# Dealing POOL's gathers out between its weight work in a routed mixture-of-experts kernel

**Profile.** How to read it: one execution, slowest core, us unless ns; L and a number is a source line. 1 busy time by engine, 2 the same in 40 slices (tenths; PEclk the granted TensorE clock), 3 DMA queues, 4 the chain that set the end, 5 groups by cost and what they waited for, 6 DMA issues and landing times.

```text
span 213.2 us, 3870 instructions
## 1 busy us (share of the span) xinstructions
PE 196.2 (92%) x1209; PEld 172.1 (81%) x1209; DVE 106.0 (50%) x306; ACT 82.7 (39%) x224; POOL 134.6 (63%) x118
## 2 busy tenths in 40 slices
PE   8699998999999944599999999999999999999992
PEld 6378996888988742589898899889888898889872
DVE  0677997954444210425443445435566544444484
ACT  2565673489432110223333233223333234324470
POOL 8200006499898778999999999999233474114700
PEclk9999999999999975599999999999999999999999
DMA  6998221999980336326436445400502211100725
GB/s 145 410 375 311 97 98 52 341 308 362 346 344 28 101 104 93 50 98 200 149 121 196 153 126 171 149 28 25 197 27 75 52 48 54 49 28 25 279 118 198
DMA packets 14402, 32.66 MB, mean 153 GB/s; under 512 B 2384, under 2 KB 7632, under 8 KB 14256
## 3 DMA queue, kind: packets, MB, share of 16 engines
q1 hardware_dynamic: 10704, 25.17, 34.8%
q0 software_dynamic: 2128, 5.64, 9.5%
q10 hardware_dynamic: 1552, 1.61, 2.3%
HBM read 25.45 MB, written 6.96 MB: 152 GB/s over the span
## 4 chain that ended last, share of the span: by engine, by line
PE 67%; DVE 10%; DMA 8%; another core or an unknown queue 6%; issue 3%; ACT 3%; SPq 1%; DVEq 0%; POOLq 0%
PE gu L1162 23%; PE gu L1171 11%; PE ya L1199 6%; PE ht L1178 6%; PE ya L1200 5%; PE ya L1201 5%; DMA x<-x_t 3%; DVE w_all L842 2%; DMA rows<-expert_rows 2%; PE xt L1142 2%; DMA rows<-cond_rows,src_i 2%; DVE hid L867 1%; DMA expert_rows<-rows,dst_i 1%; PE ya L1194 1%
## 5 line engine op out<-in xcount | busy, mean ns | idle before, releaser
L1162 PE MATMUL gu<-w_all,xs_hi 128*128 (+2 forms) x276 | 72.1, 384 | 0.1
L867 DVE TENSOR_TENSOR hid<-gu,sg 128x256 f32<-128x256 f32 x46 | 19.5, 424 | 70.9 <-ACT sg L606 69.3
L1162 PEld LDWEIGHTS gu<-w_all,xs_hi 128*128 128x128 f32 x276 | 47.7, 192 | 4.6 <-issue 0.3
L457 POOL TENSOR_TENSOR w_all<-raw,w_all 128x1024 fp32r<-128x1024 f32 (+2 forms) x15 | 46.9, 3139 | 2.8 <-DVE w_all L855 2.7
L606 ACT ACTIVATE sg<-gu 128x256 f32<-128x256 f32 x46 | 17.7, 385 | 78.6 <-PE gu L1171 65.6
L451 POOL DMA_INDIRECT rows<-cond_rows,src_i x22 | 22.4, 1020 | 32.1 <-DVE src_i L823 26.0
L1171 PE MATMUL gu<-w_all,xs_lo 128*128 (+1 forms) x138 | 41.1, 379 | 0.0
L1199 PE MATMUL ya<-w_all,h_hi 128*128 (+1 forms) x115 | 39.0, 339 | 1.6 <-DVE h_lo L882 1.2
L473 POOL DMA_INDIRECT expert_rows<-rows,dst_i x21 | 20.8, 991 | 28.5 <-DVE hid L867 11.8
L1178 PE MATMUL ht<-ident,hid 128*128 128x128 f32 x138 | 26.7, 275 | 7.4 <-DVE hid L867 5.2
L1200 PE MATMUL ya<-w_all,h_hi 128*128 (+1 forms) x115 | 33.0, 287 | 0.0
(11 more groups left out here) (189 smaller groups left out, 262.2 us busy)
## 6 DMA issues: line engine op xcount, KB each, us to landing
raw<-expert_weights SPq DMA_DIRECT2D x6, 896.0 KB, 5.5
raw<-expert_weights SPq DMA_DIRECT2D x6, 640.0 KB, 5.3
raw<-expert_weights SPq DMA_DIRECT2D x6, 512.0 KB, 4.5
expert_rows<-zeros SPq DMA_DIRECT2D x1, 2048.0 KB
rows<-expert_rows SPq DMA_DIRECT2D x4, 512.0 KB, 5.2
cond_rows<-c_rows ACTq DMA_DIRECT2D x4, 256.0 KB, 2.1
raw<-x_t SPq DMA_DIRECT2D x1, 1024.0 KB, 4.8
out_t<-raw SPq DMA_DIRECT2D x4, 256.0 KB, 2.3
```

The costliest lines, as they stand in the source:

```text
L457: return nc.gpsimd.tensor_tensor(lo_part(e, cols), from_raw(e)[:, cols], as_f32(hi_part(e, cols)), ALU.subtract)
L867: nc.vector.tensor_tensor(hid[i % HBUFS][:, :].rearrange("p (a b) -> p a b", b=P), bank[:, :].rearrange("p (a k b) -> p a k b", k=2, b=P)[ ...
L1162: nc.tensor.matmul(out, stay_hi[:, kc * P:(kc + 1) * P], moving(at, part + first + kc * P, n), start=kc == 0 and part == HI_COLS, stop=False)
```

**Old kernel.**

| | before |
|---|---|
| median of 3 executions | 217.43 us (216.16 to 218.66) |
| the profiled execution's own time | 215.68 us |
| its span | 213.2 us |
| TensorE busy | 196.2 us, 92% |
| POOL busy | 134.6 us, 63% |
| VectorE, ScalarE busy | 106.0 us, 82.7 us |
| mean granted TensorE clock | 0.968 |

**Computes.**

```python
c = x @ W.T + ((x @ A[i].T) @ Bm[i].T) * scalings[i]     # i: adapter of the sequence
weights = softmax_integer(c @ w_gate.T)                  # fixed-point exponential
top_w, top_i = jax.lax.top_k(weights, 2)
top_w = top_w / top_w.sum(axis=-1, keepdims=True)
combine = zeros((T, E)).at[arange(T)[:, None], top_i].add(top_w)
for e in range(8):                                       # w1, w3: 704 x 256, w2: 256 x 704
    h = silu(c @ w1[e].T) * (c @ w3[e].T)
    out = out + combine[:, e:e + 1] * (h @ w2[e].T)
return x + out
```

**Patch.** Before, the gathers of slots 6 to 8 stood behind expert 2's subtractions, and those of slots 9 to 22 behind expert 3's; results 0 to 6 were scattered during experts 4 to 7. Now slots 6 to 22 are given out over experts 2 to 7, one gather behind a copy or a subtraction, and all 21 scatters stand behind expert 7. Scatter `s` also waits until `s + PACE` steps have made their hidden activations, with PACE 44 instead of 42; before, only scatters 7 to 20 had that wait.

```diff
-FETCHED = {2: (CLEAR, 9), 3: (9, SLOTS)}
-SCATTERED = {4: (0, 2), 5: (2, 4), 6: (4, 5), 7: (5, 7)}
-PACE = 42
+FETCHED = {2: (CLEAR, 9), 3: (9, 12), 4: (12, 18), 5: (18, 20), 6: (20, 21), 7: (21, SLOTS)}
+PACE = 44
...
-            def beside_piece(e, k):
-                if e in SCATTERED and SCATTERED[e][0] + k < SCATTERED[e][1]:
-                    scatter(SCATTERED[e][0] + k)
+            def fetch(e, n):
+                if FETCHED[e][0] + n < FETCHED[e][1]:
+                    gather(FETCHED[e][0] + n)
...
                     ins = low(e, k)
                     if k < 2 and from_raw(e) is raw:
                         ins.then_inc(raw_free[k], 1)
+                    if k < 2:
+                        fetch(e, k)
                 tail_low(e).then_inc(w_ready, 1)
-                for s in range(*FETCHED[e]):
-                    gather(s)
+                fetch(e, 2)
...
                 high(0)
+                fetch(e, 0)
                 for k in range(len(PIECES)):
                     if k < 2:
                         high(k + 1)
+                        fetch(e, 1 + 2 * k)
                     steps += 1
                     pool.wait_ge(whi_step, steps)
                     ins = low(e, k)
                     if k < 2:
                         ins.then_inc(raw_free[k], 1)
-                        beside_piece(e, k)
+                        fetch(e, 2 + 2 * k)
                 tail_low(e).then_inc(w_ready, 1)
-                beside_piece(e, 2)
+                fetch(e, 5)
...
-            for s in range(SCATTERED[EXPERTS - 1][1], SENT):
+            for s in range(SENT):
                 pool.wait_ge(hid_done, s + PACE)
                 scatter(s)
```

**Predicted.** TensorE was taken to set the time, at 6.8 us a slot, with ScalarE holding it up in one slot. From 217.4 us, 10 of the 12.4 us lost there were subtracted, giving 207.4; predicted 207.5 us, range 203.5 to 215.5.

**After the run.** Run time went down by 4.7%.

The changed kernel took 207.23 us (median of four, 205.95 to 209.6), the kernel before 216.8 us in its four runs up to then. The medians lie 9.6 us apart. The ratio, 0.9528 with a 95% interval of 0.9434 to 0.9622 (faster by 4.7%), leaves out the execution of 209.6 us, which fell in a slower state of the chip. The profiled execution took 207.08 us, its span is 205.3 us, 7.9 us less than before, and the mean granted clock rose from 0.968 to 0.988.

A forecast was written before the change was run, and what follows sets the result against it.

The forecast's parts named there:

- 12.4 us lost in one slot: Slot from 72.58 to 91.83 us: takes 19.25 us where a slot costs TensorE 6.8; about 10 us counted as won.
- The sum: Whole kernel: 217.4 us before, less 10 us won in the slot at 72.58, gives 207.4 us.
- ScalarE waiting for its next instructions behind the gathers' packets: Slot at 72.58 us: program code for ScalarE comes late behind 14 gathers; its activations idled 4.76 and 9.51 us.
- the tail: Behind the last scatter: it still waits for its slot's result, so the tail keeps its length.
- no weights were waited for before: Expert weights: POOL starts expert 4 some 13 us sooner, and no wait for weights existed before the change.
- The 2 us or so set aside: Same stretch: a single gather and a weight load may hold a code packet a microsecond or two; clock may dip once.
- one per step of about 2.3 us: Scatters moved off experts 4 to 7: paced one per TensorE step of about 2.3 us.
- The way that the prediction named to the other side: Behind expert 7: 21 scatters, not 14, stall a later code packet 3 to 4 us; 221 us; slower by over 1% 0.06.

**Why the prediction was right, and where its account was not.**

**Right: where the time was.** The prediction had 12.4 us lost in one slot of the kernel before, at 72.6 to 91.8 us, while POOL issued 14 gathers back to back, and counted 10 of them as won. It gave 207.5 us; 207.23 was measured, 216.8 before. The main cause of the gain is that the row of 14 indirect DMAs is gone: that slot takes 6.80 us instead of 19.25. With the row kept and only the scatters moved, the kernel took 216.8 us, as before. With a row of 11 gathers standing at 87 to 100 us, ScalarE's idle times moved to 95.9 and 103.1 us, and 8.5 us were lost there. Taking the row apart was the right remedy whatever it blocked, so the time could come out although the cause was misread.

**Partly luck: the number.** The sum took 10 of the 12.4 us as won; the rest was set aside for single gathers and the clock. In the profiled executions all 12.4 came back, and 5.9 us were lost again in rows with scatters, against 0.5 before, for which the sum had no term. The two misses pull opposite ways, and that 207.5 and 207.23 lie so close owes part to it.

**Wrong: why ScalarE stood still.** The prediction read it as ScalarE waiting for its next instructions behind the gathers' packets. The one code packet from 66 to 90 us is recorded at 70.8 us, and takes as much in the kernel after (5.8% of 16 engines for a microsecond in either), where nothing stalls; between 71 and 100 us none is recorded, while ScalarE starts late at 75.35 and 86.68. And the stall follows the row, not a place in ScalarE's program: with 11 of the 14 gathers issued 20 us later and ScalarE's program unchanged, the slot at 72.86 us took 6.83 us and the loss came behind 86.55. Nor do the gathers' bytes matter: with 0.46 MB moved instead of 1.84, or with 64 rows a gather instead of 128, the same 12.6 us were lost in two slots, and the kernels took 216.6 us. What was seen in its place: TensorE's matmuls end, and the SiLU that waits only for their signal starts 12.5 us later (74.17 to 86.68), while VectorE's signal reaches TensorE at once (its product ends at 76.26, the transpose starts at 76.32). The Trainium skill, "Perfetto Trace Analysis", section "Summary: the profiler window per engine type", states that TensorE's recorded end is an estimate and that the travel of a semaphore is hidden from the window; so the trace alone can't say where between the two engines the time goes. A late end explains about 2.2 us of the 12.5 at most, as TensorE works its list in order and had begun its next matmuls at 76.32. Nor is it ScalarE alone: VectorE's copy, which also waits only for TensorE, came 3.3 us behind its matmuls in the row of seven scatters (145.42 to 148.71), and 3.2 us in the kernel with only the scatters moved (71.28 to 74.47). In each of these places the late engine waited for TensorE. That the row is the cause is shown; what it blocks is not.

**Missed: what moving the scatters was for.** The prediction looked at the moved scatters only for what they might do to the tail. With the gathers dealt out and the scatters left between POOL's weight pieces the kernel took 213.49 us, 6.3 more than with both: TensorE, no longer held up, waited 7.6 us for the weights of experts 6 and 7. That no weights were waited for before was true, but only since TensorE was 12.4 us behind: expert 7's were ready at 149.6 us in the kernel before, and with the stall gone TensorE asked for them at 143.1. Moving the scatters took POOL's last weights from 147.9 to 139.0 us and so kept the gain.

**Half right: what is given back.** The 2 us or so set aside for what might still be lost were put on single gathers beside weight loads. Those cost nothing: from 72 to 90 us TensorE was busy throughout. The prediction also had the scatters come one per step of about 2.3 us. That failed where POOL came late to them: at 140 us four of the steps that they wait for were past and three more came in time, so seven went in one row. The loss came from this row, 3.5 us and 0.9 more at half clock, and from a row of five, 1.5 us. The way that the prediction named to the other side, scatters behind expert 7 costing a stall of 3 to 4 us, did happen, but on top of the won 12.4 us. With the scatters spaced so that no seven stand in a row, the kernel took 204.73 us.

**The clock.** In the kernel before, TensorE ran at half clock (1.2 GHz; the granted clock is 0.50 from 78 to 90 us) from about 77 to 91 us, after standing idle from 74.2 to 76.3; with no idle time there the clock in the changed kernel stays full from 72 to 90 us. While TensorE has matmuls left it falls once, to 0.50 from 150 to 152 us, behind the idle 2.67 us before 149.38.

**What to carry to other kernels.**

When an engine idles before an instruction whose inputs are long made, and the profile names no releaser (or names one that had long been done), look at what another engine issues at that time: here a row of small indirect DMAs from POOL. Deal such DMAs out between the issuer's other work, two microseconds or more from one to the next (here 2.2 to 5.2 us between gathers, about 2.3 between scatters, at no loss), and look for new rows wherever a pace lets several go at once. And before counting a won stall in full, ask what the stall was hiding: which engine just behind, here POOL with its weights, comes to the path when it is gone.

**What the runs showed of the hardware.**

The loss goes by the length of the row of POOL's indirect DMAs (their number or its time, which no run tells apart), each issued 1.2 to 1.35 us after the one before. Gathers and scatters alike:

| DMAs in a row | time lost by TensorE | where |
|---|---|---|
| 3 | none | kernel before, 53 to 57 us |
| 4 | none | the scatters spaced further, 180 to 185 us |
| 5 | 0.5 to 1.6 us | all eight kernels, from about 164 to 180 us; 0.5 before, 1.5 changed |
| 7 | 3.5 us, and 0.9 in the next slot | changed kernel |
| 11 | 8.5 us | row moved behind expert 4 |
| 14 | 12.4, 12.6, 12.6 and 13.8 us | kernel before; a quarter of the bytes; half of the rows; only the scatters moved |

From seven on that is about 1.25 us for each DMA beyond the fourth (3 x 1.25 = 3.8, 7 x 1.25 = 8.8, 10 x 1.25 = 12.5), though 13.8 us were lost once; an estimate from these rows: behind the fourth, TensorE loses about as much time as the rest of the row lasts. The losses of 11 and 14 include what the half clock costs; for seven that is the 0.9 us, so the estimate is rough. Only the row of 14 was seen in more than one kernel among the long ones. DMA engines were far from full: POOL's queue had a share of 37.1% in the row of 14, and 26.1% with a quarter of the bytes, for the same loss.
